# Five weight pieces and three even multiplies per chunk at other steps, projections grouped behind an input product, six state slots in the first chunk

**Profile.** How to read it: one execution, slowest core, us unless ns; L and a number is a source line. 1 busy time by engine, 2 the same in 40 slices (tenths; PEclk the granted TensorE clock), 3 DMA queues, 4 the chain that set the end, 5 groups by cost and what they waited for, 6 DMA issues and landing times.

```text
span 917.6 us, 17820 instructions
## 1 busy us (share of the span) xinstructions
PE 702.3 (77%) x5348; PEld 453.6 (49%) x5349; DVE 589.1 (64%) x1148; ACT 472.0 (51%) x791; POOL 498.2 (54%) x426
## 2 busy tenths in 40 slices
PE   3143668785876768676785778799999999999992
PEld 1011123231322324123241556688888888888882
DVE  5998789878697886978879273665543333333330
ACT  3243346645546554565634827367755555555550
POOL 3377678855978879688796406342222333222222
PEclk9995569686877868778777898989999999999997
DMA  6999801201121121211201223355533333332222
GB/s 209 279 269 272 216 12 33 60 12 47 41 68 50 36 68 56 64 43 34 65 24 43 66 70 79 86 149 141 152 61 48 48 49 52 48 51 47 47 23 23
DMA packets 63984, 74.30 MB, mean 81 GB/s; under 512 B 5895, under 2 KB 57646, under 8 KB 63664
## 3 DMA queue, kind: packets, MB, share of 16 engines
q1 hardware_dynamic: 51632, 57.90, 22.8%
q0 software_dynamic: 12288, 15.58, 10.2%
HBM read 31.44 MB, written 43.52 MB: 82 GB/s over the span
## 4 chain that ended last, share of the span: by engine, by line
PE 59%; DVE 21%; ACT 8%; issue 8%; DMA 1%; SPq 1%; POOL 0%; POOLq 0%; ACTq 0%; DVEq 0%
PE bank L1792 6%; PE ybank L1711 6%; PE bank L1794 6%; PE bank L1793 6%; DVE weights L1224 5%; PE pre L1724 4%; PE pre L1817 3%; PE pre L1818 3%; PE pre L1816 3%; PE ybank L1816 3%; PE ybank L1817 3%; PE ybank L1818 3%; PE bank L1653 2%; ACT arena L866 2%; PE bank L1692 2%
## 5 line engine op out<-in xcount | busy, mean ns | idle before, releaser
L764 POOL DMA_INDIRECT out<-arena x64 | 102.8, 1606 | 227.5 <-DVE arena L1523 205.7
L742 POOL TENSOR_TENSOR weights<-weights,arena 128x512 f32<-128x512 f32 x128 | 181.9, 1422 | 44.3 <-DVE weights L1230 28.7
L1792 PE MATMUL bank<-arena,weights 128*128 128x256 f16 x512 | 142.4, 278 | 15.4 <-issue 7.3
L937 ACT ACTIVATE arena<-bank 128x512 f32<-128x512 f32 x128 | 76.4, 597 | 133.5 <-PE bank L1794 129.2
L1504 DVE SCALAR_TENSOR_TENSOR arena<-arena 128x512 f16<-128x512 f32 x128 | 87.5, 691 | 85.7 <-ACT arena L941 85.5
L1793 PE MATMUL bank<-arena,weights 128*128 128x256 f16 x512 | 141.9, 277 | 0.0
L1794 PE MATMUL bank<-arena,weights 128*128 128x256 f16 x512 | 141.5, 276 | 0.0
L866 ACT ACTIVATE arena<-bank 128x504 f32<-128x504 f32 x100 | 59.3, 593 | 106.4 <-PE bank L1653 103.5
L1224 DVE TENSOR_TENSOR_SCAN weights<-arena,bank 128x512 f32<-128x512 f32 x58 | 70.2, 1210 | 57.2 <-issue 32.5
L1653 PE MATMUL bank<-arena 64*128 64x256 f16 x256 | 59.9, 322 | 54.6 <-ACT arena L866 15.7
L718 POOL TENSOR_TENSOR weights<-weights,arena 128x504 f32<-128x504 f32 x55 | 71.7, 1304 | 53.1 <-DVE weights L1224 51.3
(11 more groups left out here) (284 smaller groups left out, 1595.9 us busy)
## 6 DMA issues: line engine op xcount, KB each, us to landing
dispatch_rows<-weights SPq DMA_DIRECT2D x18, 1192.5 KB, 18.2
arena<-in_w SPq DMA_DIRECT2D x64, 256.0 KB, 4.0
arena<-dispatch_rows SPq DMA_DIRECT2D x33, 265.0 KB, 2.9
out<-rows SPq DMA_DIRECT2D x8, 512.0 KB, 3.2
weights<-in_a_log SPq DMA_DIRECT2D x1, 2048.0 KB, 11.2
weights<-level_scratch SPq DMA_DIRECT2D x1, 1024.0 KB, 5.9
out<-arena POOLq DMA_INDIRECT x64, 3.8
weights<-in_w_inT SPq DMA_DIRECT2D x2, 256.0 KB, 3.1
```

The costliest lines, as they stand in the source:

```text
L742: g.tensor_tensor(pair, pair, c_sb[c % 2].unsqueeze(1).to_broadcast([P, 2, PAIRS]), ALU.mult).then_inc(odd_p, 1)
L764: g.indirect_dma_start(out=out, out_offset=bass.IndirectOffsetOnAxis(tok_i[s][:, k:k + 1], 0), in_=y_sb[s][:, k, :], in_offset=None, compu ...
L1792: mm(o, wh, x_T[s][:, 0, c, :], start=(c == 0), stop=False)
```

**Timings so far.**

- median of 3 runs: 919.87 us (917.02 to 923.29)
- profiled execution: 919.34 us, span 917.6 us
- TensorE busy: 702.3 us (77%)
- VectorE busy: 589.1 us (64%)
- GpSimd busy: 498.2 us (54%)
- ScalarE busy: 472.0 us (51%)
- granted TensorE clock, mean: 0.861 of full speed
- 300 to 360 us of the span: PE, DVE, ACT, POOL busy: 44.70, 48.37, 32.28, 49.68 us; clock 0.77
- 700 to 917 us (expert tiles), the same: 200.44, 71.01, 108.68, 62.17 us; clock 0.97

**Computes.**

```python
h = _L0_tok_ref(x, L0_tok_level_emb)
h = h + _L0_attn_ref(_layernorm(h, axis=-1), ...)
h = h + _L0_ffn_ref(_layernorm(h, axis=-1), ...)

def _L0_attn_ref(x, ...):                    # HIDDEN 256, STATE 16
    x_ssm, z = jnp.split(x @ w_in.T + b_in, 2, axis=-1)
    z = jax.nn.silu(z)
    dt = jax.nn.softplus(x_ssm @ w_dt.T + b_dt)
    Bm, Cm = x_ssm @ w_B.T + b_B, x_ssm @ w_C.T + b_C
    A = -jnp.exp(A_log)
    # per token: h = exp(A*dt) * h + dt*Bm*x ; y = sum_n h*Cm
    y = _selective_scan(x_ssm, dt, A, Bm, Cm) + D * x_ssm
    y = (y * z) @ w_out.T + b_out
    return layernorm(y + x) * gamma + beta

def _L0_ffn_ref(x, router_w, w1, w2):        # 8 experts, FFN 1024, top 2
    ...
    h = gelu(jnp.einsum('ech,ehf->ecf', expert_in, w1))
    y = jnp.einsum('ecf,efh->ech', h, w2)
```

**Change tried.** The first chunk uses six state slots: the two added ones lie in the place of a later expert's weights (free until that expert's pieces come), and each has its first column of every segment cleared. VectorE's even multiplies go from groups 4, 9, 14 to 5, 10, 15, and GpSimd takes the others. The pieces of weights go from steps 3, 9, 15, 21, 27 to 3, 9, 11, 19, 31, and the load of a piece is issued where the piece two before it is worked on. The four projections of a chunk stood at steps 9, 10, 11 and 12 at the head of the step; now all four stand in step 10, behind that step's input product and decay product.

```diff
-        RING0, RING = 4, 12
-        ring = [scratch[:, k * 1024:(k + 1) * 1024] for k in range(RING)]
+        RING0, RING, EXTRA = 4, 12, 2
+        ring = [scratch[:, k * 1024:(k + 1) * 1024] for k in range(RING)] + [
+            weights[:, 2 * 4 * WSEC:3 * 4 * WSEC].bitcast(f32)[:, k * 1024:(k + 1) * 1024] for k in range(EXTRA)]
+        first_ring = list(range(RING0)) + [RING + k for k in range(EXTRA)]
...
+        def ring_at(n):
+
+            return first_ring[n % len(first_ring)] if n < PG else n % RING
+
         def ring_slot(n):
-            return ring[slot_of(n, RING0, RING)]
+            return ring[ring_at(n)]
...
-        VEC_EVEN = [4, 9, 14]
+        VEC_EVEN = [5, 10, 15]
...
-        T_PROJECT, T_BASE = (9, 10, 11, 12), 20
+        T_PROJECT, T_BASE = {5: (0, 1, 2, 3)}, 20
...
-            return 3 + 6 * k
+            return (3, 9, 11, 19, 31)[k]
...
                     if main:
+                        if (c, q) == (1, 0):
+                            load_piece(0)
+                            load_piece(1)
                         for k, t in enumerate(early_pieces(c)):
-                            if q == max(piece_slot(k - 1), 0):
-                                load_piece(t)
+                            if q == piece_slot(k) and t + 2 < FIRST_LATE * PIECES:
+                                load_piece(t + 2)
...
             input_own(1)
+            for k in range(RING, RING + EXTRA):
+                link(g.memset(segs(ring[k][:, 0:CHUNK])[:, :, 0:1], 0.0))
...
-                before = last_user(n_, RING0, RING)
+                before = next((m for m in range(n_ - 1, -1, -1) if ring_at(m) == ring_at(n_)), None)
...
                     if prev:
-                        for j in range(TILES):
-                            if q == T_PROJECT[j]:
-                                project_out(c - 1, j)
                         if q == T_BASE:
                             row_base_terms(c - 1)
...
+                    if prev:
+                        for j in T_PROJECT.get(g, ()):
+                            project_out(c - 1, j)
                     if sums and c > 0:
                         sum_states(c, (g - T_SUM) // 2)
```

**Outcome.** Change in run time: +0.82%.

The changed kernel takes 928.42 us (median of 4 runs, 926.14 to 929.04), the kernel before 919.71 us (median of 4, 917.02 to 923.29): a ratio of 1.0082 with a 95% interval of 1.0056 to 1.0107. It is slower, by 8.7 us between the medians. The profiled execution of the changed kernel took 926.14 us and its span is 924.4 us, against 917.6 us before.

A forecast was written before the change was run, and what follows sets the result against it. VectorE was taken to set the pace in the chunks, except at the projections, where it waits for TensorE. 919.9 - 9 (seven chunks) - 4 (first chunk) = 907, put at 908 us for losses; 898 to 918 in 8 of 10 cases.

The forecast's parts named there:

- the gap stays nearly as long: VectorE's idle time at the projections: TensorE has the same work in another order, so the second scan starts hardly earlier.
- the first scan behind the gap comes some 2.5 us sooner: At the projections: the first of the two scans comes 2.5 us sooner, as two projections no longer stand before it.
- the piece in the gap takes 0.88 us off the stretch behind it: One weight piece, 0.88 us, is done in VectorE's idle time at the projections and no longer stands behind it.
- behind the gap VectorE is the limit: After VectorE's idle time at the projections, where the 0.88 us piece stood, VectorE was taken to be the limit.
- The even multiply in the gap: VectorE's even multiply, 0.67 to 1.21 us, moves into its idle time from before it, where it was partly hidden already.
- The price of ScalarE's added piece: ScalarE has one more piece before a decay copy that TensorE waits for, a cost of about 0.5 us.
- Net for each of seven chunks: Gain left after ScalarE's cost: 1.3 us for each of seven chunks, 9 us in all.
- First chunk: VectorE waits 8.7 us for sums that free state slots; two more slots take away perhaps half, 4 us.
- The strongest way to the other side: ScalarE's piece and GpSimd's even multiply delay TensorE 1.5 us every chunk: 930 us; slower by over 1%, chance 0.07.

**Why the prediction was wrong.**

The forecast was 908 us, with a faster kernel as the likely case; measured were 928.4 us against 919.7 us.

The main cause of the measured outcome: moving the weight pieces and the even multiplies each lengthened the chunks by more than the idle time that they filled. With the six slots alone the kernel took 914.3 us, with the pieces beside them 928.8 us, with the even multiplies beside them 934.1 us. Either is enough by itself: in the changed kernel, putting back only the pieces gave 930.7 us and only the even multiplies 927.4 us. A single piece, moved from behind VectorE's idle time at the projections (the gap) into it, with the loads issued earlier, cost 7.4 us beside the slots (921.7 us). In the chunk whose rows were read the moved piece brings the next scan 1.3 us nearer, as meant, and then a 4-element instruction takes 1.78 us in place of 0.74 us and another 1.84 us in place of 0.25 us, both ending when a multiply of GpSimd ends; and TensorE's granted clock at its sums and projections is 0.60 in each of chunks 4 to 6, where it was 0.76, 0.55 and 0.76. That these two are where the time goes is read from the traces and not shown by taking them away. With the low halves and the variance made by reductions, which showed no waiting for GpSimd, the changed kernel took 922.1 us and the kernel before 916.1 us, so most of the difference stayed; and the clock at the projections still differed between these two (0.51 to 0.62 against 0.76 in chunks 4 and 6). How the loss is shared between waiting for GpSimd and the clock stays open.

Step by step:

- That the gap stays nearly as long, since TensorE has the same work in another order, was nearly right. The second scan behind the gap starts 23.0 us into the mean chunk, 22.3 us before; with the projections put back where they were it still starts at 23.0 us. The same run shows that the order of the projections hardly matters for the time (931.1 against 928.4 us). The row from which a projection was priced at 1.17 us is of a chunk with the clock at 2.4 GHz; in the next chunk of the same trace the first projection took 2.08 us, and in the changed kernel it took 1.38 to 1.59 us from the fourth chunk on.
- That the first scan behind the gap comes some 2.5 us sooner was right: 16.5 against 18.8 us.
- That the piece in the gap takes 0.88 us off the stretch behind it was right for one scan interval and wrong for the time. The interval after the second scan fell from 3.0 to 1.9 us. The step of the prediction that failed is the next one, that behind the gap VectorE is the limit, so that work taken away there is time gained. VectorE's rows behind the gap are full, but part of what fills them is waiting for GpSimd: 75.0 us of the kernel before, in chunks 1 to 7, is the lengthening of instructions over their own shortest duration. Such a wait ends when GpSimd ends. Work in front of it can be free, and work taken from in front of it can merely lengthen it. In the changed kernel that lengthening is 90.4 us, and the very next interval grew from 3.7 to 5.0 us.
- The even multiply in the gap has to bring some 0.9 us of the 1.3 us per chunk, for the piece's 0.88 us less ScalarE's 0.5 us leave that open. It was priced at 0.67 to 1.21 us, of which the rows given show only the 1.21. Beside the six slots the moved even multiplies gave no gain but cost 19.8 us, with 21.3 us more lengthening of VectorE's instructions; this is the term with the wrong sign.
- The two pieces that go to steps 19 and 31 were not priced. With all three pieces moved the kernel took 928.8 us, with the gap's piece alone 921.7 us, so those two cost about 7 us more. Between these two kernels the scan intervals that got the pieces of steps 19 and 31 grew by 1.3 us each, and those of the steps that they left, 21 and 27, gave back 1.2 and 0.6 us.
- The price of ScalarE's added piece, 0.5 us on a decay copy, was about right (TensorE's transposes of rows ahead of its first sums came 0.35 us later with this piece alone, and 0.5 us later in the changed kernel than before). It does not carry the outcome: with the even multiplies moved and all pieces at their old steps the kernel took 934.1 us.
- Net for each of seven chunks: 1.3 us less was forecast, 1.6 us more was measured (58.0 against 56.4 us).
- First chunk: 4 us were forecast for two more slots. They make the first chunk 5.0 us shorter (75.8 against 80.8 us) and the kernel 5.7 us faster. What was left out is that the even multiplies' new places take half of it back (78.2 us with slots and evens). In the changed kernel 2.6 us are left.
- The strongest way to the other side was put at 930 us, 1.5 us more in every chunk, by ScalarE and GpSimd ahead of TensorE's first sums. The size came true, the path only in part: 0.7 us of it lies ahead of the second scan, the rest behind it.

The Trainium skill has the rule that was missed, in "SBUF — State Buffer", section "Who interferes with whom": VectorE and GpSimd share one pair of ports; a VectorE instruction with two SBUF inputs contends with a GpSimd instruction that reads SBUF, one in a two-port mode contends with GpSimd too, and "Issue order, not op shape, decides who blocks." This case's traces agree on who is stretched. The weight piece (two SBUF inputs) took between 0.66 and 1.75 us; the state scans, with one input in PSUM, took 1.15 to 1.22 us in all 128 cases before; and the two kinds of instruction that were replaced by `tensor_reduce`, of which the page says that it never contends on trn2, were no longer lengthened: the 32 replaced pieces took 0.65 to 0.69 us each, in both kernels. Which of two that meet is held, by the order of their starts, these traces can't show, since GpSimd's starts are rough in them.

**What to carry to other kernels.**

A busy engine is not yet the limit: lay its instructions beside their own shortest durations, and what is over is waiting that no column of idle time shows. Work that stands in front of such a wait can be free where it stands, and moving it into visible idle time can cost more than it fills; here one piece per chunk, 0.66 us of VectorE's work, cost 7.4 us when it was moved. When VectorE and GpSimd alternate on shared data, judge a move by where the following short instructions come to lie against GpSimd's long ones, and try each part of a bundle alone: here one part gave 5.7 us, and the bundle hid it under 14.1 us of loss.

**What the runs showed of the hardware.**

- A short VectorE instruction that started 0.37 us into GpSimd's issue of an indirect DMA ended only after the multiply behind that issue: 1.78 us for the variance, which takes 0.16 us where nothing is in its way, and 1.84 us for a scan of 32 elements that takes 0.22 us. A piece of 0.66 us that started 0.18 us into such an issue (366.41 us, with the slots alone) was not held. GpSimd's starts in a profile are rough, so from when on VectorE is held can't be read more closely than that.
- The chunks fall into fixed patterns. Before, chunks 3 to 6 (of 0 to 7) take 57.2, 55.3, 57.2 and 55.4 us in turn, and the first projection takes 1.17 and 1.24 us in the short ones and 2.08 us in the long ones: the clock rises from 1.2 to 2.4 GHz within 0.3 us of the projection's start, or only behind its end. In the changed kernel chunks 4 to 6 are 58.1, 58.0 and 58.0 us, and 58.0 us each with one piece moved into the gap. With that piece beside the six slots the clock rises 2.5 and 2.3 us later in chunks 4 and 6 than with the slots alone, while TensorE's transposes of the rows come only 0.35 us later; what makes the clock rise later was not tested.
- Costs of moves do not add up: beside the six slots the pieces cost 14.5 us and the even multiplies 19.8 us, and both together 16.8 us (931.1 us).
